# Attention units of a language-model tower: projection, values and down projection in other steps, the second input's transposes in another PSUM bank

## The chip, the cores and the metric

The kernel runs on one core of one Trainium2 chip. Its time is the device time of one launch in microseconds (us). A number is the median of several executions; the spans and rows below come from one profiled execution.

## The reference, cut to what matters

The model is a chain of stages on 8 sequences of 256 tokens with 192 features (float32): a token stage, a stage of 8 transformer layers, a channel attention with a mixture of experts, a last attention and a last expert stage. The first, second and fourth contain attention with 12 heads of 16 features. The 8-layer stage is what most of the time goes to:

```python
def _msa(xn, qw, qb, kw, kb, vw, vb):
    xh = xn.reshape(xn.shape[0], xn.shape[1], H, DH)
    q = jnp.einsum('bshd,hed->bshe', xh, qw) + qb
    k = jnp.einsum('bshd,hed->bshe', xh, kw) + kb
    v = jnp.einsum('bshd,hed->bshe', xh, vw) + vb
    scores = jnp.einsum('bshe,bthe->bhst', q, k) / jnp.sqrt(jnp.float32(DH))
    attn = jax.nn.softmax(scores, axis=-1)
    out = jnp.einsum('bhst,bthd->bshd', attn, v)
    return out.reshape(xn.shape[0], xn.shape[1], D)
for l in range(L):
    out = out + _msa(_layernorm(out, ln1_g[l], ln1_b[l]), qw[l], qb[l], kw[l], kb[l], vw[l], vb[l])
    h = _layernorm(out, ln2_g[l], ln2_b[l])
    h = jax.nn.gelu(h @ w1[l].T + b1[l], approximate=False)
    out = out + (h @ w2[l].T + b2[l])
```

The token stage and the last attention have one layer each, with a full projection matrix and an output projection; the token stage uses relu in its MLP, and the last attention has no MLP.

## The kernel before

All three attention stages are built by `attention_stage` with `kind` "tok", "vit" (the 8 layers) or "l1". A **unit** is one sequence of one layer: 8 units in tok and l1, 64 in vit. The five engines each run their own program, a list of bodies written out by hand: `body(i, c)` with six steps `s = 0 to 5`, one for each pair of heads. The units are staggered. In body `i`, step `s`, TensorE computes the scores of unit `i` (`scores`, for the row maxima), the transposed scores of unit `i-1` (`scores_t`, for the exponentials), the products with the values of units `i-1` and `i-2` (`weighted`), the output transposes of unit `i-2` (`output_t`), the MLP of units `i-2` and `i-3` (`mlp_input_t`, `mlp_up`, `mlp_down`) and the input transposes, the projection to queries and keys and the values of unit `i+1` (`input_t`, `project`, `values`). Engines run in program order; semaphores alone tie them together, so the order of the work is the text of the bodies.

The path of the queries and keys crosses every engine. `input_t` (TensorE) transposes the normalised input into PSUM bank 2, `input_scaled` (ScalarE) copies it to `xn`, `project` (TensorE) makes three tiles in bank 2, tile 2 in the half of the bank that tile 0 had, so it waits until both `low_parts` of tiles 0 and 1 are done. `high_parts` (ScalarE) and `low_parts` (VectorE) split each tile into two summands in `cq`. Then `stack_parts` on SyncE's DMA queue writes both to DRAM, waits for them, and reads them back in 12 transfers to the rows of `qs` and `ks`. The same queue carries `max_rows(u, hf)`, which brings the negated row maxima of half the heads through DRAM into `qs`; in SyncE's turn `i` the order is `max_rows(i-1, 1)`, `stack_parts(i+1)`, `max_rows(i, 0)`. `scores(i)` of step 0 waits for the 12 transfers of unit `i`, and `scores_t(i-1)` of step 0 for the maxima.

ScalarE also makes the exponentials (`exps`, Exp) and the MLP's activation (`hidden`, Gelu in vit); the two functions lie in different tables, and an ACT_TABLE_LOAD stands before the first use after the other one. `xn2` is the MLP's input, written by `mlp_input_scaled` from the transposes of `xh2`, which in vit went to bank 6, the bank of `weighted` and `values` too; banks 5 and 7 hold the MLP's up projection in turn, bank 5 its down projection.

## Time and profile before

| | |
|---|---|
| time, median of 3 runs (lowest to highest) | 3523.18 us (3520.49 to 3524.2) |
| the profiled execution: time, span | 3508.23 us, 3506.2 us |
| TensorE matmul busy | 2645.7 us (75% of the span) |
| VectorE busy | 1541.6 us (44%) |
| ScalarE busy | 1465.7 us (42%) |
| mean granted TensorE clock, share of full | 0.857 |
| DMA, mean over the span | 63 GB/s |

Busy time is the time in which an engine runs instructions; TensorE's includes the overlap of pipelined matmuls. The granted clock is the share of full speed that TensorE was given. The profiled execution is 15 us under the median of the runs.

### The profile page before, as it was taken

How to read it: one execution, taken by the hardware profiler on the slowest of the kernel's cores; microseconds unless marked ns; L12 is line 12 of the kernel's file. 1: busy time of each engine (PE TensorE's matmuls, PEld its weight loads, DVE VectorE, ACT ScalarE, POOL GpSimd, SP SyncE). 2: the span in 40 equal slices, each digit the busy share in tenths (PEclk: the TensorE clock that was granted, in tenths of full speed). 3: DMA queues.
4: the chain of work that ended last, by engine and by line, in shares of the span. 5: the costliest groups of instructions: out<-in, count | busy, mean ns of one | idle time of the engine just before them, and what ended most of it. 6: DMA issues, size and time to landing. Idle time of an engine off the chain costs nothing. (4 is left out here: it accounts for less than half of the span.)

```text
span 3506.2 us, 59216 instructions
## 1 busy us (share of the span) xinstructions
PE 2645.7 (75%) x17304; PEld 1973.1 (56%) x17304; DVE 1541.6 (44%) x4205; ACT 1465.7 (42%) x2997; POOL 525.2 (15%) x2089
## 2 busy tenths in 40 slices
PE   2677457888788888888888888888565873666998
PEld 1455335555565655555555555556334872445998
DVE  2354534454445445455444554444223544444221
ACT  0333125455545555455555555555231321333433
POOL 1021212221222222222122221222100000000000
PEclk8788759899989889899998998989785895777999
DMA  4331033333343333343233333332010422331000
GB/s 86 70 61 25 23 69 70 75 78 71 59 86 69 72 77 61 72 86 71 66 79 66 69 86 70 69 68 48 12 37 3 177 96 57 70 70 69 0 0 18
DMA packets 254757, 219.99 MB, mean 63 GB/s; under 512 B 73648, under 2 KB 246704, under 8 KB 254640
## 3 DMA queue, kind: packets, MB, share of 16 engines
q1 hardware_dynamic: 248880, 217.07, 27.5%
q0 software_dynamic: 768, 1.57, 0.4%
q8 instruction: 45, 0.74, 0.1%
q10 hardware_dynamic: 4992, 0.02, 0.1%
q14 instruction: 72, 0.59, 0.1%
HBM read 150.53 MB, written 68.03 MB: 62 GB/s over the span
## 5 line engine op out<-in xcount | busy, mean ns | idle before, releaser
L827 DVE TENSOR_REDUCE vit_mx<-vit_ps 128x4 f32<-128x1024 f32 x384 | 469.4, 1222 | 765.5 <-PE vit_ps L448 765.2
L656 ACT ACTIVATE vit_pt<-vit_ps 128x512 f32<-128x512 f32 x768 | 416.5, 597 | 196.2 <-PE vit_ps L469 194.7
L539 PE MATMUL vit_ps<-vit_xn,vit_w 128*128 128x256 f32 x1536 | 432.3, 430 | 34.0 <-DVE vit_yb L901 33.9
L469 PE MATMUL vit_ps<-vit_qs,vit_ks 64*128 64x256 f32 x1536 | 246.2, 320 | 233.3 <-DMA vit_qs<-negated_maxima 154.9
L539 PEld LDWEIGHTS vit_ps<-vit_xn,vit_w 128*128 128x128 f32 x1536 | 308.5, 215 | 164.8 <-DVE vit_yb L901 58.4
L469 PEld LDWEIGHTS vit_ps<-vit_qs,vit_ks 64*128 64x128 f32 x1536 | 162.3, 198 | 310.3 <-issue 157.4
L549 PE MATMUL vit_ps<-vit_w,vit_hid 128*128 128x192 f32 x1536 | 304.3, 344 | 0.6 <-ACT vit_hid L684 0.6
L489 PE MATMUL vit_ps<-vit_pt,vit_va 128*32 128x256 f32 x3072 | 268.1, 478 | 18.5 <-ACT vit_xn L675 18.5
L549 PEld LDWEIGHTS vit_ps<-vit_w,vit_hid 128*128 128x128 f32 x1536 | 262.0, 201 | 33.0 <-issue 31.9
L448 PE MATMUL vit_ps<-vit_ks,vit_qs 48*128 48x256 f32 x1536 | 207.8, 333 | 67.7 <-DMA vit_ks<-query_key_parts 65.3
L684 ACT ACTIVATE vit_hid<-vit_ps,vit_b 128x256 f32<-128x256 f32 x384 | 174.9, 472 | 169.6 <-PE vit_ps L539 168.8
L448 PEld LDWEIGHTS vit_ps<-vit_ks,vit_qs 48*128 48x128 f32 x1536 | 128.1, 191 | 162.4 <-issue 128.9
L359 POOL TENSOR_TENSOR x_stream<-x_stream,vit_att 128x384 f32 (+1 forms) x64 | 64.2, 1003 | 880.5 <-DVE vit_att L852 880.5
L81 POOL TENSOR_TENSOR vit_rt<-vit_rt 128x2 f32<-128x2 f32 x384 | 74.3, 193 | 630.2 <-DVE vit_rt L767 610.0
L489 PEld LDWEIGHTS vit_ps<-vit_pt,vit_va 128*32 128x32 f32 x3072 | 97.8, 126 | 118.2 <-issue 76.5
L820 DVE SCALAR_TENSOR_TENSOR vit_cq<-vit_ps,vit_cb,vit_cq 128x256 fp32r<-128x256 f32 x192 | 87.0, 481 | 166.3 <-ACT vit_cq L642 166.3
L649 ACT ACTIVATE vit_mt<-vit_ps 24x128 f32<-24x128 f32 x128 | 34.0, 266 | 293.9 <-PE vit_ps L459 287.5
L1784 ACT ACTIVATE ex_hid<-ex_ps,ex_b 128x256 f32<-128x256 f32 x192 | 91.0, 474 | 151.6 <-PE ex_ps L1730 151.6
L776 DVE TENSOR_SCALAR vit_xh<-x_stream,vit_mv,vit_rt 128x192 f32 (+1 forms) x256 | 121.2, 514 | 66.6 <-POOL vit_rt L87 66.6
L662 ACT ACTIVATE vit_ot<-vit_ps 128x256 f32<-128x256 f32 x192 | 73.6, 383 | 153.9 <-PE vit_ps L489 153.9
L1743 PE MATMUL ex_ps<-ex_w,ex_hid 128*128 128x192 f32 x768 | 129.8, 326 | 0.0
L418 PE MATMUL vit_ps<-vit_xn,vit_wc 128*128 128x256 f32 x384 | 122.3, 429 | 5.0 <-DVE vit_cq L820 3.0
(366 smaller groups left out, 4693.6 us busy)
## 6 DMA issues: line engine op xcount, KB each, us to landing
query_key_parts<-vit_cq SPq DMA_DIRECT2D x128, 384.0 KB, 2.8
vit_qs<-query_key_parts SPq DMA_DIRECT2D x384, 96.0 KB, 3.0
vit_ks<-query_key_parts SPq DMA_DIRECT2D x384, 96.0 KB, 4.0
moe_w<-in_moe_w_dram SPq DMA_DIRECT2D x16, 768.0 KB, 4.5
moe_w<-in_moe_w_dram SPq DMA_DIRECT2D x16, 576.0 KB, 5.0
query_key_parts<-tok_cq SPq DMA_DIRECT2D x16, 384.0 KB, 3.0
vit_w<-in_vit_w_dram SPq DMA_DIRECT2D x8, 768.0 KB, 4.1
query_key_parts<-l_cq SPq DMA_DIRECT2D x16, 384.0 KB, 2.8
```

Of the source, the lines that this page charges most:

```text
L418: last = mm(out, wc[:, 0, m, :], xn[:, m % 2, :], start=True, stop=True)
L448: last = mm(ps[:, a, t * S:(t + 1) * S], qs[r:r + MROW, c, p, t * P:(t + 1) * P], ks[r:r + MROW, c, k_slot(p), :], start=True, stop=True)
L469: last = mm(ps[:, 3 + a, t * S:(t + 1) * S], ks[r:r + SLOT, c, k_slot(p), t * P:(t + 1) * P], qs[r:r + SLOT, c, p, :], start=True, stop=True)
L489: last = mm(ps[32 * j:32 * j + 32, 6, 0:S], va[:, c, t, hd, :], pt[:, hd, t, :], start=(t == 0), stop=(t == T - 1), skip_group_check=True)
L539: last = mm(ps[:, 5 + 2 * ((m + 1) % 2), 0:S], w1[:, c, m * P:(m + 1) * P], xn2[:, c, :], start=(c == 0), stop=(c == 1))
L549: last = mm(ps[:, 5, t * D:(t + 1) * D], hid[:, m, t * P:(t + 1) * P], w2[:, m, :], start=(m == 0), stop=(m == FC - 1))
L656: go(pt[:, hd, :, :].rearrange("p t s -> p (t s)"), ps[:, 3 + a, :], ACT.Exp, scale=SCALE).then_inc(p_ready, 1)
L684: go(hid[:, m, :], ps[:, 5 + 2 * ((m + 1) % 2), 0:S], ACT.Relu if tok else ACT.Gelu, bias=b1[:, m:m + 1]).then_inc(h_ready, 1)
L776: last = v.tensor_scalar(dst[:, t, :], src(t), mv[:, n, t, 0:1], rt[n][:, 3, t:t + 1], ALU.subtract, ALU.mult)
L827: v.tensor_reduce(mx[:, p // HALF, p % HALF, :], ps[:, 0:2, :].rearrange("p a (t s) -> p (a t) s", t=T), AX.X, ALU.max).then_inc(mx_done, 1)
L1743: last = mm(ps[:, 2 + 2 * (j % 2) + t, 0:D], hid[:, j % 2, q, t * P:(t + 1) * P], w[:, q, :], start=(q == 0), stop=(q == FC - 1))
L1784: go(hid[:, j % 2, q, :], ps[:, q % 2, 0:S], func, bias=bias).then_inc(h_read, 1)
```

## The change

No work is added or removed. Only the order inside the bodies changes, the waits that the new order asks for, and the bank of `mlp_input_t` in vit.

```diff
@@ TensorE
 def values(u):
-    wait_from(pe, oT_ready, (u - 2) * GROUPS + 1)
+    wait_from(pe, oT_ready, (u - 2) * GROUPS + 2)
 def weighted(u, c, g):
-    if g == 1:
+    if g > 0:
+        pe.wait_ge(oT_ready, u * GROUPS + g)
+    if g == 2:
         pe.wait_ge(v_ready, upto(u + 3))
-        if vit:
-            wait_from(pe, xn2_ready, 2 * u)
-    if g == 2:
-        pe.wait_ge(oT_ready, u * GROUPS + 2)
 def mlp_input_t(u):
     pe.wait_ge(xhat2_ready, u + 1)
-    if vit:
-        pe.wait_ge(v_ready, upto(u + 4))
-    else:
+    if tok:
         wait_from(pe, y_read, u)
-    transposes(xh2, 6 if vit else 5).then_inc(xT2_done, 1)
+    transposes(xh2, 7 if vit else 5).then_inc(xT2_done, 1)
@@ TensorE, body
             if back2:
                 weighted(i - 2, c2, 2)
-            if vit and back3:
-                mlp_up(i - 3, range(2, FC))
             if nxt:
                 input_t(i + 1)
-            if tok and back3:
-                mlp_up(i - 3, range(0, FC))
+            if mlp and back3:
+                mlp_up(i - 3, range(2 if vit else 0, FC))
         if s == 1:
+            if nxt:
+                project(i + 1, (0, 1))
             if back2:
                 output_t(i - 2)
             if nxt:
-                project(i + 1, (0, 1))
+                project(i + 1, (2,))
             if vit and back1:
                 scores_t(i - 1, c1, s)
         if s == 2:
-            if nxt:
-                project(i + 1, (2,))
             if proj and back2:
                 normed_t(i - 2)
...
         if s == 3:
-            if nxt:
-                values(i + 1)
             if now:
                 max_t(i, 0)
             if proj and back2:
                 project_out(i - 2)
             if mlp and back3:
-                mlp_down(i - 3, 1, range(0, FC // 2))
+                mlp_down(i - 3, 1)
         if s == 4:
+            if back1:
+                weighted(i - 1, c1, 1)
             if vit and back2:
                 mlp_input_t(i - 2)
-            if mlp and back3:
-                mlp_down(i - 3, 1, range(FC // 2, FC))
-            if back1:
-                weighted(i - 1, c1, 1)
-        if s == 5 and vit and back2:
-            mlp_up(i - 2, range(0, 2))
+        if s == 5:
+            if nxt:
+                values(i + 1)
+            if vit and back2:
+                mlp_up(i - 2, range(0, 2))
@@ ScalarE, body
-            if tok and back1:
+            if not vit and back1:
                 exps(i - 1, 0)
             if back2:
                 out_t(i - 2, 2)
-            if vit and back3:
-                hidden(i - 3, range(2, FC))
             if nxt:
                 input_scaled(i + 1)
-            if tok and back3:
-                hidden(i - 3, range(0, FC))
-            if not tok and back1:
+            if mlp and back3:
+                hidden(i - 3, range(2 if vit else 0, FC))
+            if nxt:
+                high_parts(i + 1, (0, 1))
+            if vit and back1:
                 exps(i - 1, 0)
         if s == 1:
             if nxt:
-                high_parts(i + 1, (0, 1))
+                high_parts(i + 1, (2,))
             if back1:
                 exps(i - 1, 1)
         if s == 2:
             if back1:
                 exps(i - 1, 2)
-            if nxt:
-                high_parts(i + 1, (2,))
...
         if s == 4:
-            if vit and back2:
-                mlp_input_scaled(i - 2)
             if back1:
                 exps(i - 1, 4)
                 out_t(i - 1, 1)
+            if vit and back2:
+                mlp_input_scaled(i - 2)
@@ VectorE, body
+        if s == 4 and vit and back2:
+            output_normed(i - 2)
         if now:
             maxima(i, s)
+        if s == 1 and nxt:
+            low_parts(i + 1, (0, 1))
         if s == 1 and back2:
             output(i - 2)
         if s == 1 and nxt:
-            low_parts(i + 1, (0, 1))
-        if s == 2 and nxt:
             low_parts(i + 1, (2,))
...
-        if s == 3 and nxt:
-            values(i + 1, (c + 1) % COPIES)
-        if s == 3 and vit and back2:
-            output_normed(i - 2)
         if s == 3 and proj and back2:
             projected(i - 2)
-        if s == 4 and later:
+        if s == 3 and later:
             input_stats(i + 2)
-        if s == 4 and tok and back3:
+        if s == 4 and mlp and back3:
             mlp_out(i - 3)
-        if s == 5 and vit and back3:
-            mlp_out(i - 3)
+        if s == 5 and nxt:
+            values(i + 1, (c + 1) % COPIES)
         if s == 5 and later:
             input_normed(i + 2)
```

TensorE in vit, from the end of step 0 to step 2, before. `vit_pt` is `weighted`, `vit_w1` is `mlp_up`, `vit_xh` is `input_t`, `vit_ks` into `vit_ps` is `scores`, `vit_ot` is `output_t`, `vit_wc` is `project`, `vit_qs` into `vit_ps` is `scores_t`:

```order
L489 MATMUL vit_ps<-vit_pt,vit_va 32x256 x8
L539 MATMUL vit_ps<-vit_xn2,vit_w1 128x256 x8
L397 MATMUL vit_ps<-ident,vit_xh 128x128
L397 MATMUL vit_ps<-ident,vit_xh 64x128
...
L448 MATMUL vit_ps<-vit_ks,vit_qs 128x256 x4
L502 MATMUL vit_ps<-ident,vit_ot 128x128 x6
L418 MATMUL vit_ps<-vit_xn,vit_wc 128x256 x2
L469 MATMUL vit_ps<-vit_qs,vit_ks 128x256 x4
L448 MATMUL vit_ps<-vit_ks,vit_qs 128x256 x4
L469 MATMUL vit_ps<-vit_qs,vit_ks 128x256 x4
L418 MATMUL vit_ps<-vit_xn,vit_wc 128x256
```

The same place of the changed kernel:

```order
L487 MATMUL vit_ps<-vit_pt,vit_va 32x256 x8
L397 MATMUL vit_ps<-ident,vit_xh 128x128
L397 MATMUL vit_ps<-ident,vit_xh 64x128
...
L535 MATMUL vit_ps<-vit_xn2,vit_w1 128x256 x8
L448 MATMUL vit_ps<-vit_ks,vit_qs 128x256 x4
L418 MATMUL vit_ps<-vit_xn,vit_wc 128x256 x2
L500 MATMUL vit_ps<-ident,vit_ot 128x128 x6
L418 MATMUL vit_ps<-vit_xn,vit_wc 128x256
L469 MATMUL vit_ps<-vit_qs,vit_ks 128x256 x4
L448 MATMUL vit_ps<-vit_ks,vit_qs 128x256 x4
L469 MATMUL vit_ps<-vit_qs,vit_ks 128x256 x4
```

The input transposes went ahead of the eight up projection matmuls, the first two projection tiles ahead of the output transposes, and the third tile ahead of three groups of scores.

ScalarE in vit, steps 0 to 2, before. `vit_xn` is `input_scaled`, `vit_hid` is `hidden`, `vit_pt` is `exps` and `vit_cq` is `high_parts`:

```order
L684 ACTIVATE vit_hid<-vit_ps,vit_b1 128x256 x4
L633 ACTIVATE vit_xn<-vit_ps,vit_ln1 128x256
L633 ACTIVATE vit_xn<-vit_ps,vit_ln1 64x256
L656 ACT_TABLE_LOAD
L656 ACTIVATE vit_pt<-vit_ps 128x512 x2
L642 ACTIVATE vit_cq<-vit_ps,vit_cb 128x256 x2
L656 ACTIVATE vit_pt<-vit_ps 128x512 x4
L642 ACTIVATE vit_cq<-vit_ps,vit_cb 128x256
```

The same place of the changed kernel:

```order
L626 ACTIVATE vit_xn<-vit_ps,vit_ln1 128x256
L626 ACTIVATE vit_xn<-vit_ps,vit_ln1 64x256
L677 ACTIVATE vit_hid<-vit_ps,vit_b1 128x256 x4
L635 ACTIVATE vit_cq<-vit_ps,vit_cb 128x256 x2
L649 ACT_TABLE_LOAD
L649 ACTIVATE vit_pt<-vit_ps 128x512 x2
L635 ACTIVATE vit_cq<-vit_ps,vit_cb 128x256
L649 ACTIVATE vit_pt<-vit_ps 128x512 x4
```

The high parts of tiles 0 and 1 now run ahead of the table load and of the first pair of exponentials, the high part of tile 2 ahead of the second and third pair.

## Rows read from the trace of the kernel before

**Rows 1.** Busy time by stretch: vit, then l1; engines, granted clock, DMA share, GB/s.

```profile
core 0 of [0], span 3506.2 us
...
440.00:2490.00 2050.00, 1672.96 (x11136) 1167.87 (x11136) 982.64 (x2744) 1049.44 (x2045) 424.90 (x1661) 0.89 0.33 70
2930.00:3200.00 270.00, 168.39 (x1096) 112.62 (x1096) 109.46 (x274) 83.39 (x188) 18.85 (x97) 0.72 0.28 58
```

**Rows 2.** The line of `maxima` in vit: 384 instructions, six to a unit.

```profile
L827 DVE TENSOR_REDUCE vit_mx<-vit_ps x384: 1210/1225/1226, 464.7 to 2432.9; 128x4 f32<-128x1024 f32 x192
```

**Rows 3.** TensorE, one vit unit: start, us, engine, line, tensors, [idle before, releaser].

```profile
1512.72 0.80 PE L469 MATMUL vit_ps<-vit_qs,vit_ks 64*128 64x256 f32 x4 [2.51 <-DMA vit_qs<-negated_maxima]
...
1515.72 4.30 PE L539 MATMUL vit_ps<-vit_xn,vit_w 128*128 128x256 f32 x16
...
1520.39 0.51 PE L448 MATMUL vit_ps<-vit_ks,vit_qs 48*128 48x256 f32 x4
1520.83 0.88 PE L502 MATMUL vit_ps<-ident,vit_ot 128*128 128x128 f32 x6
1521.57 1.13 PE L418 MATMUL vit_ps<-vit_xn,vit_wc 128*128 128x256 f32 x4
...
1526.09 0.70 PE L418 MATMUL vit_ps<-vit_xn,vit_wc 128*128 128x256 f32 x2
1526.72 1.07 PE L489 MATMUL vit_ps<-vit_pt,vit_va 128*32 128x256 f32 x16
...
1529.87 0.50 PE L448 MATMUL vit_ps<-vit_ks,vit_qs 48*128 48x256 f32 x4
...
1540.90 0.50 PE L448 MATMUL vit_ps<-vit_ks,vit_qs 48*128 48x256 f32 x4 [1.05 <-DMA vit_ks<-query_key_parts]
1543.93 0.56 PE L469 MATMUL vit_ps<-vit_qs,vit_ks 64*128 64x256 f32 x4 [2.53 <-DMA vit_qs<-negated_maxima]
```

**Rows 4.** ScalarE, the same unit, in order of time.

```profile
1520.50 1.02 ACT L633 ACTIVATE vit_xn<-vit_ps,vit_ln 128x256 f32<-128x256 f32 x2
1521.53 1.28 ACT L656 ACT_TABLE_LOAD   x1
1522.83 1.08 ACT L656 ACTIVATE vit_pt<-vit_ps 128x512 f32<-128x512 f32 x2
1523.80 0.84 ACT L642 ACTIVATE vit_cq<-vit_ps,vit_cb 128x256 fp32r<-128x256 f32 x2
...
1526.94 0.47 ACT L642 ACTIVATE vit_cq<-vit_ps,vit_cb 128x256 fp32r<-128x256 f32 x1
```

**Rows 5.** VectorE, the same unit.

```profile
1524.91 0.88 DVE L820 SCALAR_TENSOR_TENSOR vit_cq<-vit_ps,vit_cb,vit_cq 128x256 fp32r<-128x256 f32 x2 [1.86 <-ACT vit_cq L642]
...
1527.55 0.48 DVE L820 SCALAR_TENSOR_TENSOR vit_cq<-vit_ps,vit_cb,vit_cq 128x256 fp32r<-128x256 f32 x1 [0.64 <-ACT vit_cq L642]
...
1539.21 1.27 DVE L776 TENSOR_SCALAR vit_xh<-x_stream,vit_mv,vit_rt 128x192 f32 x2 [0.55 <-POOL vit_rt L87]
```

**Rows 6.** SyncE's DMA queue, the same unit: start, time to issue, transfers.

```profile
1528.06 0.38 SPq L279 DMA_DIRECT2D query_key_parts<-vit_cq  x1
1531.07 2.72 SPq L287 DMA_DIRECT2D vit_qs<-query_key_parts  x6
...
1536.76 0.32 SPq L292 DMA_DIRECT2D negated_maxima<-vit_mt  x1
1541.05 1.45 SPq L298 DMA_DIRECT2D vit_qs<-negated_maxima  x2
```

**Rows 7.** Busy time and granted clock (third from the end), start of the unit.

```profile
1512.00:1516.00 4.00, 3.28 (x22) 1.57 (x23) 0.00 (x0) 0.41 (x2) 0.00 (x0) 0.50 0.02 5
```

**Rows 8.** TensorE in one l1 unit, step 1.

```profile
3062.96 1.27 PE L469 MATMUL l_ps<-l_qs,l_ks 64*128 64x256 f32 x4 [0.49 <-ACT l_pt L656]
...
3065.50 2.43 PE L421 MATMUL l_ps<-l_xn,l_wc 128*128 128x256 f32 x8
```

**Rows 9.** TensorE in one tok unit, step 0.

```profile
190.93 0.47 PE L459 MATMUL tok_ps<-ident,tok_nm 128*128 128x128 f32 x1 [2.83 <-DVE tok_nm L838]
```

More of the change, by code:

```diff
@@ L672, in mlp_input_scaled @@
                 for c, k in KC:
-                    src, dst = ps[0:k, 6 if vit else 5, c * S:(c + 1) * S], xn2[0:k, c, :]
+                    src, dst = ps[0:k, 7 if vit else 5, c * S:(c + 1) * S], xn2[0:k, c, :]
                     if vit:
```

## The prediction, made before the changed kernel had run

> **What bounds the kernel now.** I read the stretches first. Of 3506 us, vit takes about 2050, with TensorE busy 1673 us (82%) at a granted clock of 0.89; l1 takes 270 at 0.72 [rows 1]. So no engine is full. The line of the maxima, six to a unit, runs from 464.7 to 2432.9 us in vit: 1968.2 us over 383 gaps, 30.8 us a unit [rows 2]. Then I read one vit unit engine by engine. TensorE starts the `scores_t` of step 0 at 1512.72 and those of the next unit at 1543.93, 31.2 us later. The reader is to see where TensorE stands at the unit's end: 1.05 us until `vit_ks` has landed, then 2.53 us until the maxima in `vit_qs` have [rows 3]. Both come over SyncE's queue, so the end of a unit is set by a chain and not by TensorE's work.
>
> Followed back from 1543.93, the chain is: the maxima's last transfers issued at 1541.05, their first at 1536.76, behind the 12 transfers of `stack_parts` that begin at 1531.07, 3.0 us after the low parts left at 1528.06 [rows 6]. These wait for the low part of tile 2, 1527.55 to 1528.03 [rows 5], this for its high part, 1526.94 to 1527.41 [rows 4], this for the third projection tile at 1526.09 [rows 3]. That tile waits for the low parts of tiles 0 and 1, 1524.91 to 1525.79 [rows 5], these for the high parts, 1523.80 to 1524.64, which stand behind the table load (1.28) and a pair of exponentials [rows 4]. Their tiles began at 1521.57, because `input_scaled` ended at 1521.52 [rows 3, 4], and that waited for transposes behind 4 us of up projection. The chain closes through `scores_t` of step 0, which the rest of TensorE's step 0 follows. From low part to the next `scores_t` it is 15.90 us (1528.03 to 1543.93), from `scores_t` (1512.72) to low part 15.31: together 31.2, the unit.
>
> **The change, part by part.** It alters the second half of that chain only. I keep 1512.72 and lay out the rows again.
>
> 1. *Input transposes ahead of `mlp_up`.* Both are still done by 1520.39, when the scores of step 1 start [rows 3]: the same work, nothing gained. But `input_scaled` (1.02 us) now runs beside the up projection and is off the path.
> 2. *Tiles 0 and 1 ahead of the output transposes.* They start in their place, at 1520.83 instead of 1521.57 [rows 3]: 0.74 earlier, done 1.13 later at 1521.96.
> 3. *High parts ahead of the table load.* They start at about 1522.0 and take 0.84, to 1522.84, against 1524.64: 1.80 earlier. The table load follows (start to start with the next instruction 1.30), so the first exponentials begin at 1524.14 instead of 1522.83 [rows 4]: 1.31 us later.
> 4. *Low parts ahead of `output`.* With the 0.27 us that lay between high and low part, 1523.11 to 1523.99. The third tile then runs 1524.05 to 1524.75; TensorE waits about a microsecond for it, its transposes being done.
> 5. *High part of tile 2 behind one pair of exponentials, not three.* ScalarE is free for it 0.97 us after the pair begins (1522.83 to 1523.80 now [rows 4]), at 1525.11; before it was 1526.94. **1.83 us earlier**, and so is all behind it: the low part would end at 1526.20, the maxima would land at 1542.10.
>
> *Is TensorE there in time?* This cover has to be checked. The second `scores_t` of step 1 waits for exponentials until 1525.2, the one of step 2 until about 1526.6 (high part to 1525.5, then a second pair of 1.08), so `weighted` starts near 1526.9 instead of 1526.72, and step 3 at 1530.05 instead of 1529.87 (3.15 us between them [rows 3]). From there to the end of the work took 9.98 us (1529.87 to 1540.90 less the wait of 1.05). TensorE arrives at 1540.0; the maxima land at 1542.1. There are 1.6 us to spare, and a few tenths more where `mlp_out` a step earlier and `mlp_up`'s own waits shorten. If this cover were gone, each us late would count in full.
>
> *Values to step 5, down projection in one piece, bank 7.* These move TensorE's work between steps 3 and 5, inside the same 1.6 us of cover: 0. The new wait of `weighted` for `oT_ready` and the later one of `values` ask for `out_t` copies made a step before; behind `values` only the first two up projection chunks queue. SyncE's queue holds the same transfers; `max_rows(i, 0)` needs its transpose, now nearer in step 3, only when the 12 transfers are issued, 5 us later. 0.
>
> *The clock.* Of vit's time (1 - 0.89) / 0.5 = 22% ran at the lower level, 1.2 GHz [rows 1]; it lies behind the waits at the unit's end: clock 0.50 from 1512 to 1516 [rows 7]. That is 6.8 us of a unit against 18% idle, 5.6 us. If the slow time fell with the idle (1.83 of 5.6), 2.2 us would run at full speed and save at most 1.1. From the other side: the new wait for the third tile may itself bring a slow stretch, costing 0.3. I take 0.4, below the middle, since the long wait of 2.5 us stays.
>
> So vit: the first three units fill the pipeline, 60 follow: 60 x (1.83 + 0.4) = 134 us.
>
> *l1.* Tiles start 2.54 us after `scores_t` [rows 8]; without the transposes between, and the 0.49 us wait for exponentials which now come first on ScalarE, about 1.8 earlier; the high part of tile 2 no longer follows two pairs of exponentials, up to 1.2 more. Between 1.8 and 3.0, I take 2.4, x 7 units = 17 us.
>
> *tok.* Here step 0 waits 2.83 us for VectorE, at the end of its step 5 [rows 9]; `values` (0.62 us) is put ahead of that. What the projection gains this takes back: 0, between -1 and +1 us for 5 units.
>
> **Sum:** 134 + 17 + 0 = 151 us. Against the profiled execution, 3508.2 - 151 = 3357; the runs' median is 15 us above it, 3523.2 - 151 = **3372 us**.
>
> The table load now stands on the path (step 3), so its price matters. Row: 1.30 us from its start to the next activation, the load itself 1.28 [rows 4]. The Trainium skill (ScalarE: Activation LUTs, section "What ACT_TABLE_LOAD costs") gives 1283 ns for the load and 1380 ns of drain, 2.66 us for a switch. The first half agrees with the row; of the drain the row shows nothing, the activation before ended at 1521.52 and the load began at 1521.53. By the page the path would be 1.36 us longer than by the row wherever the drain does not hide; that is a rival below.
>
> **The rivals.**
> - *Forecast, 64%:* the chain shortens by 1.5 to 2.7 us a unit with the clock. With l1 this spans 3341 to 3416.
> - *More, 13%:* shorter waits free the clock in most units: 3 us a unit, 3523 - 180 - 17 = 3326. For it: 6.8 slow us a unit are there to be won. Against: the 2.53 us wait stays as it is.
> - *Half, 11%:* late exponentials hold TensorE. They come 1.31 us later and TensorE's three waits in steps 1 and 2 add up, so that 1 us a unit is left: 3523 - 60 - 17 = 3446. Against: the 1.6 us of cover.
> - *A load on the path costs more, 4%:* if behind the high parts 1.36 us more show, 0.47 us a unit are left: 3523 - 28 - 17 = 3478. This is the outcome by the page's figure; the row speaks against it.
> - *Nothing, 3%:* the maxima or another chain is late at the same time: 3523. Against: on rows 6 the maxima wait for the queue alone.
> - *Slower, 5%:* `input_t` now stands ahead of `mlp_up`, and TensorE can't go round it. `xh` was ready at 1540.48 [rows 5] and was wanted behind the up projection; now it is wanted 3.0 us behind `scores_t` (1512.72 to 1515.72 [rows 3]), at 1545.1, and VectorE has `values` ahead (0.62). Four microseconds are left. If `input_normed` came 4 + 2.2 us late or more, all of it falls on the path; at 7 us late that is 0.8 us a unit, 3571. Against: VectorE is busy 48% of vit.
>
> **How the numbers follow.** The point is that of the forecast. The range 3325 to 3430 holds the forecast and most of the "more" case and leaves out the others, about two in ten. No change can be told within 0.2% (7 us): faster 0.92, same 0.03, slower 0.05.
>
> **What would show it.** Right: vit's maxima 28.3 to 29.3 us a unit; tiles 0 and 1 directly behind the scores of step 1; ACT_TABLE_LOAD behind two `high_parts`; low part of tile 2 about 13.5 us behind `scores_t` of step 0 instead of 15.3; the 1.05 us wait for `vit_ks` gone or small, the one for `vit_qs` still near 2.5. Wrong: a wait of `mlp_up` or `input_t` in step 0 on `xh`; waits of `scores_t` on `vit_pt` that add to more than 3 us; a granted clock in vit under 0.89; tok units longer than before.

## The result, and the profile after

| | before | after |
|---|---|---|
| median of the runs of this comparison (lowest to highest) | 3521.84 us (3520.18 to 3524.2) | 3322.77 us (3313.94 to 3365.87) |
| profiled execution, span | 3506.2 us | 3328.7 us |
| mean granted clock | 0.857 | 0.858 |

The ratio is 0.9426, with a 95% interval of 0.9392 to 0.946: faster, as forecast, but the median lies 49 us under the point and 2 us under the range's lower end. One of the four runs after, 3365.87 us, is in a slower state and is left out of the ratio; the other three lie between 3313.94 and 3330.55. From span to span it is 177.5 us against the 151 of the sum. Another 22 us of the 49 are no part of the sum: the profiled execution stood 15 us under the median of its runs before, and stands 8 us over it after. So the profiled execution, 3330.55, lies inside the range, and 2 us outside it is less than the runs differ by; what is worth explaining is the 26 us between the sum and the spans.

The line of engines on the page of the kernel after:

```profile
PE 2621.0 (79%) x17304; PEld 1987.3 (60%) x17304; DVE 1494.5 (45%) x4205; ACT 1454.5 (44%) x2997; POOL 531.2 (16%) x2089
```

The line of the maxima in the kernel after, by tile (count, ns minimum/median/maximum, first and last start in us); it answers to [rows 2]:

```profile
L818 DVE TENSOR_REDUCE vit_mx<-vit_ps x384: 1211/1224/1226, 462.0 to 2278.1; 128x4 f32<-128x1024 f32 x192
L818 DVE TENSOR_REDUCE l_mx<-l_ps x48: 1211/1224/1225, 2788.2 to 2987.5; 128x4 f32<-128x1024 f32 x48
L818 DVE TENSOR_REDUCE tok_mx<-tok_ps x48: 1210/1221/1225, 71.7 to 325.2; 128x4 f32<-128x1024 f32 x48
```

In vit they run over 1816.1 us instead of 1968.2: 152.1 gained, 28.45 us a unit. The same line ran from 2940.8 to 3164.8 in l1 before, 224.0 us, now 199.3: 24.7 gained. In tok it was 72.7 to 327.9, 255.2 us, now 253.5: 1.7. Together that is 178.5 us, which covers the 177.5.

The stretches after, in the columns of [rows 1] (vit, l1):

```profile
440.00:2300.00 1860.00, 1620.12 (x10998) 1164.74 (x11002) 929.55 (x2723) 1027.56 (x2023) 422.53 (x1636) 0.89 0.37 77
2750.00:3020.00 270.00, 176.24 (x1120) 115.71 (x1120) 122.92 (x303) 84.85 (x193) 19.48 (x101) 0.72 0.30 64
```

The granted clock of vit is 0.89 as in [rows 1], and that of l1 0.72. By these means the clock gave nothing. The units say otherwise. ("Full clock" below is a granted clock of 1.0, 2.4 GHz; "slow" is the lower level, 1.2 GHz, 0.50.) TensorE's rows of one unit after (start and busy time in us; [idle before <- what it waited for]):

```profile
1297.12 0.50 PE L448 MATMUL vit_ps<-vit_ks,vit_qs 48*128 48x256 f32 x4
1297.55 1.13 PE L418 MATMUL vit_ps<-vit_xn,vit_wc 128*128 128x256 f32 x4
1298.52 0.82 PE L500 MATMUL vit_ps<-ident,vit_ot 128*128 128x128 f32 x6
1300.86 0.70 PE L418 MATMUL vit_ps<-vit_xn,vit_wc 128*128 128x256 f32 x2 [1.52 <-DVE vit_cq L811]
...
1304.17 1.93 PE L487 MATMUL vit_ps<-vit_pt,vit_va 128*32 128x256 f32 x16
1306.03 3.91 PE L545 MATMUL vit_ps<-vit_w,vit_hid 128*128 128x192 f32 x12
1309.87 0.51 PE L448 MATMUL vit_ps<-vit_ks,vit_qs 48*128 48x256 f32 x4
...
1318.90 0.51 PE L469 MATMUL vit_ps<-vit_qs,vit_ks 64*128 64x256 f32 x4
1319.60 1.07 PE L487 MATMUL vit_ps<-vit_pt,vit_va 128*32 128x256 f32 x16
...
1321.09 3.62 PE L535 MATMUL vit_ps<-vit_xn,vit_w 128*128 128x256 f32 x16
1324.64 0.50 PE L448 MATMUL vit_ps<-vit_ks,vit_qs 48*128 48x256 f32 x4
```

The order is the new one: tiles 0 and 1 right behind the scores of step 1, tile 2 behind a wait of 1.52 us. Behind that wait `weighted` takes 1.93 us and the down projection 3.91; the same work takes 1.07 and 2.22 at full clock. At the unit's end nothing waits for the maxima, and step 0 runs at full clock: 5.74 us from `scores_t` to the scores of step 1, where [rows 3] show 7.67 (1512.72 to 1520.39). Now another unit of the same execution:

```profile
725.06 0.70 PE L418 MATMUL vit_ps<-vit_xn,vit_wc 128*128 128x256 f32 x2 [1.45 <-DVE vit_cq L811]
...
729.15 2.22 PE L545 MATMUL vit_ps<-vit_w,vit_hid 128*128 128x192 f32 x12
...
743.26 0.80 PE L469 MATMUL vit_ps<-vit_qs,vit_ks 64*128 64x256 f32 x4 [2.48 <-DMA vit_qs<-negated_maxima]
...
744.40 1.94 PE L487 MATMUL vit_ps<-vit_pt,vit_va 128*32 128x256 f32 x16
...
747.17 4.88 PE L535 MATMUL vit_ps<-vit_xn,vit_w 128*128 128x256 f32 x16
751.99 0.51 PE L448 MATMUL vit_ps<-vit_ks,vit_qs 48*128 48x256 f32 x4
```

Here step 2 runs at full clock, TensorE comes 2.48 us before the maxima, and step 0 takes 8.73 us. The stretches of the kernel after that hold the slow part of the first unit, its step 0, and the slow part of the second (the clock is the third number from the end):

```profile
1303.00:1310.00 7.00, 7.00 (x34) 5.28 (x36) 2.68 (x13) 1.86 (x4) 2.33 (x12) 0.54 0.67 189
1316.00:1323.00 7.00, 7.00 (x54) 5.28 (x53) 3.46 (x8) 5.31 (x11) 1.20 (x3) 1.00 0.02 4
738.00:752.00 14.00, 11.24 (x58) 7.57 (x56) 2.88 (x8) 5.79 (x12) 0.70 (x1) 0.76 0.08 11
```

So a unit has **two places for its slow stretch**, and they differ in worth: in step 0 it lies on the chain that sets the unit, in step 2 beside SyncE's 12 transfers. I cut 57 units of vit in each profiled execution at the low part of tile 2 and took two durations from TensorE's rows: step 0 (`scores_t` to the scores of step 1; 5.6 to 6.2 us at full clock, 7.2 to 8.9 when slow) and step 2 (`weighted` to the next scores; 3.15 us at full clock, 4.4 to 6.0 when slow, from 3.9 in e5). Times and waits are means over the 57 units.

| kernel | ratio to before | us a unit | wait for the maxima | units with slow step 0 alone | slow step 2 alone | both | neither |
|---|---|---|---|---|---|---|---|
| before | 1 | 31.26 | 2.51 | 43 | 0 | 14 | 0 |
| after | 0.9426 | 28.52 | 1.39 | 18 | 35 | 4 | 0 |
| e1, input transposes first | 0.9947 | 31.00 | 2.73 | 57 | 0 | 0 | 0 |
| e2, projection order | 0.9618 | 29.38 | 0.13 | 0 | 53 | 4 | 0 |
| e3, back half | 1.0021 | 31.20 | 2.6 | 35 | 1 | 21 | 0 |
| e4, front half (e1 + e2) | 0.9557 | 29.11 | 0.83 | 22 | 31 | 2 | 2 |
| e5, before, end filled | 0.9765 | 30.00 | 0.11 | 0 | 29 | 0 | 28 |
| e6, after, step 1 filled | 0.9575 | 29.45 | 2.36 | 40 | 10 | 4 | 3 |
| e7, after, both filled | 0.9277 | 27.86 | 0.19 | 1 | 6 | 0 | 50 |
| e8, after, exponentials first | 0.9493 | 28.90 | 0.53 | 0 | 52 | 5 | 0 |
| e9, after, end filled | 0.962 | 29.18 | 0.05 | 0 | 46 | 0 | 11 |
| e10, after, values in step 3 | 0.9452 | 28.30 | 1.30 | 13 | 28 | 1 | 15 |
| e11, front half, both filled | 0.952 | 28.88 | 0.09 | 0 | 17 | 0 | 40 |
| e12, after, both filled, smaller | 0.9284 | 27.60 | 0.82 | 3 | 9 | 0 | 45 |

Before, all 57 units have the slow stretch in step 0, 14 of them a second one in step 2. After, 35 have it in step 2 alone and take 27.6 us, and 22 still have it in step 0 and take 29.9.

### The profile page after: what moved, and what is told of

It reads as the page before. It is cut to its first block and busy times, and to the rows that moved or that the text cites. A ratio compares the mean times of both kernels' runs of the same rounds, so it can differ in the third digit from the quotient of the medians.

```text
span 3328.7 us, 59152 instructions
## 1 busy us (share of the span) xinstructions
PE 2621.0 (79%) x17304; PEld 1987.3 (60%) x17304; DVE 1494.5 (45%) x4205; ACT 1454.5 (44%) x2997; POOL 531.2 (16%) x2089
## 5 line engine op out<-in xcount | busy, mean ns | idle before, releaser
L535 PE MATMUL vit_ps<-vit_xn,vit_w 128*128 128x256 f32 x1536 | 377.9, 398 | 2.7 <-ACT vit_xn L668 2.7
L545 PE MATMUL vit_ps<-vit_w,vit_hid 128*128 128x192 f32 x1536 | 324.8, 369 | 0.6 <-ACT vit_hid L677 0.6
L535 PEld LDWEIGHTS vit_ps<-vit_xn,vit_w 128*128 128x128 f32 x1536 | 292.7, 202 | 52.0 <-issue 4.1
L545 PEld LDWEIGHTS vit_ps<-vit_w,vit_hid 128*128 128x128 f32 x1536 | 296.6, 222 | 43.0 <-issue 41.9
L418 PEld LDWEIGHTS vit_ps<-vit_xn,vit_wc 128*128 128x128 f32 x384 | 64.5, 195 | 128.8 <-DVE vit_cq L811 113.2
L397 PE MATMUL vit_ps<-ident,vit_xh 128*128 128x128 f32 (+1 forms) x512 | 96.3, 318 | 46.4 <-DVE vit_xh L767 46.0
```

The costliest lines, as they stand in the source:

```text
L397: last = tr(ps[0:k, bank, c * S + t * P:c * S + (t + 1) * P], src[:, t, c * P:c * P + k], ident[:, :])
L418: last = mm(out, wc[:, 0, m, :], xn[:, m % 2, :], start=True, stop=True)
L535: last = mm(ps[:, 5 + 2 * ((m + 1) % 2), 0:S], w1[:, c, m * P:(m + 1) * P], xn2[:, c, :], start=(c == 0), stop=(c == 1))
L545: last = mm(ps[:, 5, t * D:(t + 1) * D], hid[:, m, t * P:(t + 1) * P], w2[:, m, :], start=(m == 0), stop=(m == FC - 1))
```

## The experiments

Each batch (e1 to e4, e5 to e8, e9 to e11, e12) ran on one chip with runs of the kernel before; ratios are to those, and ratios of two batches stand beside each other only with that in mind. First the change in parts.

**e1: the input transposes ahead of the up projection, alone.**

```diff
-            if vit and back3:
-                mlp_up(i - 3, range(2, FC))
             if nxt:
                 input_t(i + 1)
-            if tok and back3:
-                mlp_up(i - 3, range(0, FC))
+            if mlp and back3:
+                mlp_up(i - 3, range(2 if vit else 0, FC))
```

(with `input_scaled` moved in the same way on ScalarE)

> The kernel before with one part of the change: in step 0 of vit the input transposes and their copy go ahead of the last four up projection chunks. Theory (order of the chain): the projection still stands behind the output transposes, which end where the copy ended before, so nothing is gained: 3515 to 3530 us, time over that of before 0.998 to 1.002. Rival (the copy's place is what counts): about 0.8 us a unit from the projection's earlier start, 50 us, 0.985.

Measured: 3499.11 us against 3517.91, ratio 0.9947 (0.9927 to 0.9967). This is between the expectation and its rival. From the first projection tiles to the third the unit lost 0.73 us (3.80 instead of 4.53). That isn't step 2 of the sum: the two tiles started 0.19 us later behind the scores of step 1 (1.37 instead of 1.18). It is ScalarE, where the copy no longer stands between `hidden` and the table load, so that the high parts start 2.87 us behind these scores instead of 3.41. Together the chain from the scores of step 1 to the low part lost 0.56 us. But the wait for the maxima grew from 2.51 to 2.73, and step 0 stayed slow in every unit, 0.2 us longer. What is left is 0.26 us a unit.

**e2: the order of projection, high and low parts, alone.**

```diff
+            if nxt:
+                project(i + 1, (0, 1))
             if back2:
                 output_t(i - 2)
             if nxt:
-                project(i + 1, (0, 1))
+                project(i + 1, (2,))
```

(with the high and low parts in the same order, the first exponentials of l1 ahead of the high parts)

> The kernel before with the projection's part of the change alone: tiles 0 and 1 ahead of the output transposes, tile 2 in step 1, the high parts ahead of the table load and the exponentials, the low parts ahead of the output (and in l1 the first exponentials first). Tiles 0 and 1 still wait for the input's copy, so of the 1.7 us that the change took out of the chain 0.7 are missing. Theory: 1.0 us a unit in vit, 20 to 25 us in l1, and what the clock adds (0 to 1 us a unit): 3380 to 3440 us, 0.960 to 0.977. Rival (steps 3 to 5 bring the gain): within 0.5% of before.

Measured: 3382.59 us, 0.9618 (0.9582 to 0.9654), inside the expectation. This part carries the change: vit has 106.5 of its 152.1 us from it (1861.7 us between first and last maxima), l1 has 21.3 of its 24.7 us from it (202.7 us between first and last maxima), and in vit the slow stretch moves to step 2 in 53 of 57 units, the wait for the maxima being 0.13 us.

**e3: values, down projection, bank 7, alone.**

```diff
         if s == 3:
-            if nxt:
-                values(i + 1)
...
-    transposes(xh2, 6 if vit else 5).then_inc(xT2_done, 1)
+    transposes(xh2, 7 if vit else 5).then_inc(xT2_done, 1)
```

(with the rest of the change outside steps 0 to 2)

> The kernel before with the rest of the change alone: values in step 5, the down projection in one piece, the second input's transposes in bank 7, the VectorE work of steps 3 to 5 in its new places. Theory (the chain over SyncE's queue sets the end of a unit): 0, between -5 and +5 us, 0.998 to 1.002. Rival (TensorE's later half set when the clock falls): 0.5 to 1 us a unit, 0.98 to 0.99.

Measured: 3522.48 us, 1.0021 (1.0003 to 1.0038): no gain, as forecast for a TensorE that waits 2.5 us at the unit's end anyway.

**e4: e1 and e2 together.**

```diff
+            if nxt:
+                input_t(i + 1)
...
+            if nxt:
+                project(i + 1, (0, 1))
```

(the two diffs above, nothing of e3)

> The two parts of steps 0 to 2 together, without the rest: the changed kernel less values in step 5, the down projection in one piece and bank 7. Theory: all of the gain, 3310 to 3340 us, 0.94 to 0.95. Rival (the back half keeps TensorE in time for the shorter chain): TensorE comes late to step 0, 20 to 60 us of the 200 are missing, 0.95 to 0.965.

Measured: 3367.43 us, 0.9557 (0.9514 to 0.9599): the expectation missed, its rival held. The full change is at 0.9426. So the back half, worth nothing on the kernel before, is worth 1.3% on top of the front half (0.6 us a unit in vit, 29.11 to 28.52). What it takes away stands in TensorE's waits, from 570 to 2200 us (us in total, times, longest), here of e4:

```profile
PE vit_ps L469 <- DMA vit_qs<-negated_maxima: 48.5, 28, 3.3
PE vit_ps L539 <- DVE vit_yb L897: 31.1, 56, 0.6
PE vit_ps L489 <- ACT vit_xn L673: 15.6, 56, 0.3
```

and of the kernel after:

```profile
PE vit_ps L418 <- DVE vit_cq L811: 85.1, 57, 1.5
PE vit_ps L469 <- DMA vit_qs<-negated_maxima: 79.1, 46, 4.1
```

The waits of step 4 for ScalarE's copy out of bank 6 and of step 5 for VectorE's read of bank 5, 46.7 us in 56 units, are gone. In e4 they make TensorE late at the unit's end, where only half of the units still wait for the maxima.

Then the clock. The theory of this batch was that the slow stretches are what the waits leave behind, so that work in place of a wait would give the time back. Extra multiplications of the identity into a bank that is free at that moment, which nothing reads, take the place of a wait; they leave what is computed as it is.

**e5: the kernel before with the wait at the unit's end filled.**

```diff
+    if p == 0:
+        wait_from(pe, p_ready, u * H - 1)
+        for _ in range(10):
+            mm(ps[:, 3, 0:P], ident[:, :], ident[:, :], start=True, stop=True)
```

(in `scores_t`, ahead of the wait for the maxima)

> The kernel before, and between the scores and the transposed scores of step 0 ten extra matmuls (identity by identity, 128 x 128) into bank 3, where TensorE waits 2.5 us for the maxima anyway; their results are overwritten. In the profile of before no vit unit ran its step 0 at full clock: 7.7 us from scores_t to the next scores, where the changed kernel's units with a granted clock of 1.0 take 5.74. Theory (the long wait at the end of a unit brings the lower clock, and that is on the chain): 5.7 to 6.5 in most units, 1.0 to 1.9 us a unit off, 3400 to 3460 us, 0.967 to 0.983. Rival (the lower clock comes with the place in the program or from elsewhere): 7.5 or more stays, 0.998 to 1.01.

Measured: 3448.51 us against 3536.05, 0.9765 (0.9719 to 0.9811), inside the expectation. At least 2.5 us of useless work in every unit make the kernel 1.9 to 2.8% faster. The filling stands in tok and l1 too, but between first and last maxima vit gains 63.3 us, tok 7.6 and l1 0.1. In TensorE's rows of e5 the filling stands where the wait was, and the work of step 0 behind it is at full clock:

```profile
1313.89 2.50 PE L466 MATMUL vit_ps<-ident 128*128 128x128 f32 x20
1316.31 0.51 PE L473 MATMUL vit_ps<-vit_qs,vit_ks 64*128 64x256 f32 x4
...
1317.01 1.07 PE L493 MATMUL vit_ps<-vit_pt,vit_va 128*32 128x256 f32 x16
```

Step 0 to the scores of step 1 falls from 7.70 to 5.78 us, no unit has it slow; 0.5 us of this is given back at the unit's end. In 10 of the 57 units the filling itself ran slow and took 3.8 to 4.1 us: there the slow stretch lies in the useless work.

**e6: the kernel after with the new wait of step 1 filled.**

```diff
             if back2:
                 output_t(i - 2)
+            if vit and back2:
+                for _ in range(6):
+                    mm(ps[:, 5, 0:P], ident[:, :], ident[:, :], start=True, stop=True)
             if nxt:
                 project(i + 1, (2,))
```

> The changed kernel and, in vit, six extra matmuls (identity by identity, 128 x 128) into bank 5 between the output transposes and projection tile 2, where TensorE waits 1.5 us for the low parts; results overwritten. In its fast units the slow stretch lies right behind this wait (the products with the values 1.93 instead of 1.07 us, the first down projection 3.9 instead of 2.2). Theory (this wait brings it): it vanishes from there, TensorE reaches the next step 0 two to three us earlier and then waits there for the maxima, which may bring the slow stretch to step 0 instead: between 0.98 and 1.01 of the changed kernel, 3260 to 3355 us. Rival (the slow stretch has no effect anywhere but in step 0, and stays away from it): same as the changed kernel within 0.5%, 3305 to 3340 us.

Measured: 3393.55 us, 0.9575 (0.9513 to 0.9637), slower than the kernel after (0.9426) and by more than expected: the direction was right, the size above the range. Its unit, in TensorE's rows:

```profile
1290.84 1.50 PE L578 MATMUL vit_ps<-ident 128*128 128x128 f32 x12
...
1296.54 2.22 PE L545 MATMUL vit_ps<-vit_w,vit_hid 128*128 128x192 f32 x12
...
1310.60 0.80 PE L469 MATMUL vit_ps<-vit_qs,vit_ks 64*128 64x256 f32 x4 [2.47 <-DMA vit_qs<-negated_maxima]
...
1311.73 1.94 PE L487 MATMUL vit_ps<-vit_pt,vit_va 128*32 128x256 f32 x16
```

With step 2 at full clock (in 43 of 57 units) TensorE is early at the unit's end, waits 2.47 us, and pays there. All 57 units wait for the maxima (2.36 us), 44 have step 0 slow. It is the state of the kernel before, brought back, with the shorter chain.

**e7: both filled.** (The additions of e5 and e6 on the kernel after.)

```diff
+        for _ in range(10):
+            mm(ps[:, 3, 0:P], ident[:, :], ident[:, :], start=True, stop=True)
...
+                for _ in range(6):
+                    mm(ps[:, 5, 0:P], ident[:, :], ident[:, :], start=True, stop=True)
```

> The changed kernel with both fillings: six extra matmuls ahead of tile 2 and ten ahead of the transposed scores of step 0. Theory: step 0 at full clock in nearly all units (5.74 us), a unit of about 27.4 to 27.7 us in all of vit instead of 28.4: 3260 to 3300 us, 0.926 to 0.937 of before. Rival (the ten matmuls, about 2.2 us, are late in units in which TensorE does not wait): no better than the changed kernel, 3315 to 3350 us.

Measured: 3282.14 us (3278.32 to 3286.37), 0.9277 (0.9239 to 0.9314), as expected, faster than both kernels. 50 of 57 units have no slow stretch. The stretch of vit in e7:

```profile
440.00:2300.00 1860.00, 1747.95 (x13178) 1333.02 (x13176) 947.36 (x2793) 1033.26 (x2043) 431.80 (x1665) 0.97 0.38 77
```

**e8: the kernel after with the first exponentials ahead of the high parts.**

```diff
-            if nxt:
-                high_parts(i + 1, (0, 1))
             if vit and back1:
                 exps(i - 1, 0)
+            if nxt:
+                high_parts(i + 1, (0, 1))
```

> The changed kernel with one thing taken back: in vit, ScalarE makes the first pair of exponentials, and so the table load, ahead of the high parts of tiles 0 and 1, as before. They then start about when the pair ends: the load no longer waits for the projection. Theory: high parts 1.2 to 1.3 us later than in the changed kernel, all of the chain behind them too, 60 units: 3390 to 3430 us, 0.964 to 0.975 of before. Rival (only the place of tile 2's high part and of the projection count): within 20 us of the changed kernel.

Measured: 3356.38 us, 0.9493 (0.9455 to 0.9532): 0.7% above the kernel after, less than expected and more than the rival had. ScalarE's rows of e8 and the third tile on TensorE:

```profile
1303.14 1.28 ACT L649 ACT_TABLE_LOAD   x1
1304.43 1.08 ACT L649 ACTIVATE vit_pt<-vit_ps 128x512 f32<-128x512 f32 x2
1305.40 0.84 ACT L635 ACTIVATE vit_cq<-vit_ps,vit_cb 128x256 fp32r<-128x256 f32 x2
```

```profile
1307.45 0.70 PE L418 MATMUL vit_ps<-vit_xn,vit_wc 128*128 128x256 f32 x2 [2.69 <-DVE vit_cq L811]
```

The third tile comes 1.17 us later in the unit (4.45 us behind the first two, not 3.28), and the wait for it is 2.69 us instead of 1.5. But behind it step 2 is slow in all 57 units, TensorE is late, and step 0 is slow in only 5: 5.86 us instead of 6.60 on average. 0.74 of the 1.17 us are paid back there.

**e9: only the wait at the unit's end filled, on the kernel after.** (The addition of e5.)

```diff
+        for _ in range(10):
+            mm(ps[:, 3, 0:P], ident[:, :], ident[:, :], start=True, stop=True)
```

> The changed kernel with ten extra 128 x 128 identity matmuls into the unused bank 3 between scores and scores_t of step 0 (all three kinds), and none ahead of the third projection tile: the fourth of the four combinations. Theory (a unit has two waits of 1.5 to 2.5 us behind which TensorE slows, one at the end of the unit, whose slow stretch lies on the path, and one in step 2, whose slow stretch lies in cover): with only the wait at the unit's end filled, step 0 takes 5.7 to 5.8 us in all units and the slow stretch stays in step 2, where it costs little; 27.7 to 28.1 us a unit, ratio to before 0.928 to 0.938, near the kernel with both fillings (0.928). Rival (both waits have to go, because the slow stretch of step 2 makes TensorE late at step 0 once the other is gone): low part to scores_t of step 0 grows to 16.6 us or more with no wait for the maxima, 28.5 us a unit or more, ratio 0.943 or above.

Measured: 3386.43 us against 3520.26, 0.962 (0.9594 to 0.9645). The theory as I had put it falls, its rival holds: a slow stretch in step 2 costs nothing only while TensorE has time to spare. The down projection of step 2 in two units of e9, one of the slow kind and one of the other:

```profile
1278.99 3.67 PE L549 MATMUL vit_ps<-vit_w,vit_hid 128*128 128x192 f32 x12
...
1476.81 2.22 PE L549 MATMUL vit_ps<-vit_w,vit_hid 128*128 128x192 f32 x12
```

The 2.5 us of filling, where the kernel after waits 1.39 on average, have used up what TensorE had to spare; a shorter filling at this place alone was not run. The 46 units with step 2 slow take 29.59 us, the 11 without 27.47. From low part to the next `scores_t` it is 17.5 us, with no wait for the maxima: TensorE sets the unit.

**e10: the kernel after with the values back in step 3** (TensorE and VectorE, and their waits).

```diff
     if s == 3:
+        if nxt:
+            values(i + 1)
...
-        if nxt:
-            values(i + 1)
```

> The changed kernel with the values back in step 3 (TensorE and VectorE) and the waits that go with that place; the second input's transposes stay in bank 7 and the down projection in one piece. It asks which piece of the back half is worth something on top of the front half (0.956 without the back half, 0.943 with it). Theory (the bank: the products of step 4 and the up projection of step 5 no longer wait for ScalarE's copies out of bank 6): as the changed kernel, ratio 0.939 to 0.947. Rival (the place of the values: 0.6 us of TensorE's work and a VectorE instruction ahead of the score transposes of step 3): ratio 0.951 to 0.958, as the front half alone.

Measured: 3326.38 us, 0.9452 (0.942 to 0.9484), as expected. The place of the values is not what the back half gains by; by subtraction it is what is left of it, bank 7 with the places of `mlp_input_t` and `mlp_out` and the down projection in one piece. These were not run apart.

**e11: the front half with both fillings.** (The additions of e7 on e4.)

```diff
+        for _ in range(10):
+            mm(ps[:, 3, 0:P], ident[:, :], ident[:, :], start=True, stop=True)
...
+                for _ in range(6):
+                    mm(ps[:, 5, 0:P], ident[:, :], ident[:, :], start=True, stop=True)
```

> The front half alone (input transposes and projection moved; values, down projection and bank as before) with both fillings. It asks whether the back half works through the clock or through TensorE's waits. Theory (through waits: in steps 4 and 5 TensorE waits 0.3 and 0.6 us for ScalarE's copy out of bank 6 and so comes late to step 0, which filling can't mend): step 0 takes 5.8 us in all units, but low part to scores_t of step 0 stays at 16.3 to 16.8 us with no wait for the maxima; 28.1 to 28.6 us a unit, ratio 0.935 to 0.945, above the changed kernel with both fillings (0.928). Rival (through the clock alone): as that kernel, 0.926 to 0.931.

Measured: 3350.4 us, 0.952 (0.9494 to 0.9547), above both expectations. No unit has step 0 slow, yet low part to `scores_t` takes 17.2 us without a wait for the maxima. The waits of the back half stand there in full:

```profile
PE vit_ps L543 <- DVE vit_yb L904: 31.1, 56, 0.6
PE vit_ps L493 <- ACT vit_xn L680: 15.6, 56, 0.3
```

Filling cannot mend a TensorE that is late; it makes it later, since e4 waits only 0.83 us where the filling takes 2.5. With the waits of the back half gone (e7) the same fillings give 0.9277, and a unit 27.86 us instead of 28.88.

**e12: both filled, six multiplications at the unit's end.** If ten are more than the wait needs, fewer give time back. Against e7:

```diff
-        for _ in range(10):
+        for _ in range(6):
             mm(ps[:, 3, 0:P], ident[:, :], ident[:, :], start=True, stop=True)
```

> The changed kernel with both fillings, the one at the unit's end cut from ten matmuls to six. With ten it takes 2.5 us of TensorE's time; the quietest units are 27.12 us long and in them TensorE waits for nothing at the unit's end, so TensorE's filled work sets them. With six the filling is 1.0 us shorter and a wait for the maxima of up to 1 us comes back. Theory (a wait of 1 us ahead of step 0 leaves the clock alone in nearly all units, and the maxima land a few tenths earlier than TensorE reached them): step 0 stays at 5.8 us in over 50 of 57 units, 27.4 to 27.9 us a unit, ratio 0.922 to 0.930. Rival (the slow stretch comes back behind the shorter wait): step 0 above 6 us in a third of the units or more, over 28.2 us a unit, ratio 0.937 or above.

Measured: 3259.72 us against 3513.6, 0.9284 (0.9262 to 0.9306). A unit is 27.60 us instead of 27.86, the wait for the maxima back at 0.82 us, step 0 slow in 3 units. By the ratios it equals e7, as expected; these two are the best versions found.

## Why the prediction was wrong, point by point

Of the 26 us between the sum and the spans, vit has 18 (152.1 against 134), l1 8, tok 2, and 1 us went elsewhere.

**Steps 1 to 5: right.** The first unit shown above, counted from the scores of step 1, beside the forecast counted from 1520.39. ScalarE, VectorE and SyncE of that unit:

```profile
1298.81 0.84 ACT L635 ACTIVATE vit_cq<-vit_ps,vit_cb 128x256 fp32r<-128x256 f32 x2 [1.11 <-PE vit_ps L418]
1299.67 1.28 ACT L649 ACT_TABLE_LOAD   x1
1300.96 1.08 ACT L649 ACTIVATE vit_pt<-vit_ps 128x512 f32<-128x512 f32 x2
1301.94 0.48 ACT L635 ACTIVATE vit_cq<-vit_ps,vit_cb 128x256 fp32r<-128x256 f32 x1
```

```profile
1302.56 0.48 DVE L811 SCALAR_TENSOR_TENSOR vit_cq<-vit_ps,vit_cb,vit_cq 128x256 fp32r<-128x256 f32 x1 [0.88 <-ACT vit_cq L635]
```

```profile
1303.07 0.38 SPq L279 DMA_DIRECT2D query_key_parts<-vit_cq  x1
...
1316.04 1.43 SPq L298 DMA_DIRECT2D vit_qs<-negated_maxima  x2
```

| behind the scores of step 1 | forecast | measured |
|---|---|---|
| high parts of tiles 0 and 1 | 1.6 | 1.69 |
| third tile | 3.66 | 3.74 |
| first exponentials | 3.75 | 3.84 |
| high part of tile 2 | 4.72 | 4.82 |
| end of its low part | 5.81 | 5.92 |
| last transfers of the maxima issued | 18.83 | 18.92 |

Over the 57 units the three parts of the chain from the scores of step 1 to the low part changed by -0.75 (1.18 to 0.43), -1.25 (4.53 to 3.28) and +0.25 us (1.99 to 2.24): -1.75, against 1.83 forecast. 60 times 1.75 are 105 us of the 110 in the sum for it. The 60 itself was 3 too many: the 57 units give 156.2 us between low parts, and with the other six it is 156.1, so that outside the 57 nothing was gained.

**The clock, 0.4 us a unit: this step failed.** Step 0 went from 7.70 to 6.60 us on average, -1.10; low part to `scores_t` grew by 0.12, so the term is near 1.0, more than twice 0.4. That was the upper bound I gave (1.1), but for a wrong reason, so that its nearness is luck. I let the slow time fall with the idle time. It didn't fall as a share, the clock stayed at 0.89: it changed its place. I also entered the new wait for the third tile only as a possible cost of 0.3. It is the source of the gain: it draws the slow stretch to step 2, TensorE gets late by about what it had to spare, the wait for the maxima goes, and step 0 runs at full clock. e6 fills that wait and loses 1.5 points of the ratio; e5 fills the other wait on the kernel before and gains 2.3% (1.9 to 2.8) with none of the change. So both directions are shown. "The long wait of 2.5 us stays" was wrong too: it is 1.39 us on average, 2.5 in the units with step 0 slow and 0.7 in the others.

**"Is TensorE there in time?": right about the maxima, wrong about the cover.** I had TensorE 1.6 us early. `weighted` started 7.05 us behind the scores of step 1 (forecast 6.5), but the scores of step 3 12.75 us behind, not 9.7, since both pieces between ran at the lower level. `scores_t` followed at 21.78 us without a wait, when the maxima were forecast to land at 21.7. Their transfers were issued at 18.92 us, and before it was 2.88 us from there to `scores_t` (1541.05 to 1543.93), which makes 21.80. The cover was used to the last tenth.

**Values, down projection, bank 7, "0": right alone (e3), wrong in the change.** I reasoned inside the 1.6 us of cover and named "a few tenths more" where waits shorten. They are 0.83 us a unit, and with the cover gone they count: 0.9557 to 0.9426, 1.3%, some 46 us, and 0.6 us a unit in vit's 57 units. In the sum of the unit they are not a term of their own; they are why low part to `scores_t` grew by only 0.12 us.

**l1, 17 us: too small.** 24.7 measured, 3.2 us a unit over the 47 gaps (3.5 over the 7 units of the sum), where I had bounds of 1.8 and 3.0. 21.3 of it come with the order of the projection alone (e2: 202.7 us between first and last maxima of l1). TensorE's rows of a unit of l1 after, then the stretches of step 1 before and after (clock third from the end):

```profile
2896.50 0.59 PE L448 MATMUL l_ps<-l_ks,l_qs 48*128 48x256 f32 x4
2896.93 0.40 PE L469 MATMUL l_ps<-l_qs,l_ks 64*128 64x256 f32 x4
2897.40 1.96 PE L421 MATMUL l_ps<-l_xn,l_wc 128*128 128x256 f32 x8
```

```profile
3062.00:3066.00 4.00, 3.51 (x16) 2.90 (x15) 1.48 (x3) 1.39 (x4) 0.00 (x0) 0.50 0.01 2
```

```profile
2896.00:2900.00 4.00, 3.93 (x25) 2.89 (x23) 1.23 (x1) 1.19 (x4) 0.00 (x0) 0.91 0.01 3
```

`scores_t` of step 1 now starts 0.43 us behind the scores and takes 0.40 us. In [rows 8] it began at 3062.96, took 1.27, and the tiles came 2.54 us behind its start; here they come 0.47 behind it. That is 2.07 earlier, and with the wait of 0.49 ahead of it 2.56. I had counted only the transposes (1.34) and the wait (0.49), 1.8. The missing part is `scores_t` itself, and it has two halves. About 0.4 us is its second pair, which had stood behind the exponentials too. The other 0.4 is the clock: the four matmuls in one go take 0.80 us slow and 0.40 at full clock, and step 1 ran at 0.50 before and at 0.91 in this unit. By the same clock the eight matmuls of the tiles take 1.96 us instead of 2.43. Before, the 2.5 us from the start of this `scores_t` are at 0.50 in 5 of the 6 units that can be read this way; after, in 1 of 5; in e2, in none of 5. So the mis-sized term is the 1.8, and the sum for l1 had no clock in it at all; the mean clock of l1, 0.72 before and after, hides that too. **tok**: 0 forecast, 1.7 us gained of 255.

**The rivals.** *More* (3 us a unit, 3326) came nearest. It put the gain in the clock, and what I held against it, that the 2.53 us wait stays, was the error above. But its mechanism, "shorter waits free the clock in most units", isn't what happened either: step 0 was freed in 35 of 57 units because step 2 took the slow stretch over. *A load on the path* (3478): 1.29 us from the load to the next activation (1299.67 to 1300.96), as in [rows 4], no more. The Trainium skill (ScalarE: Activation LUTs, section "What ACT_TABLE_LOAD costs") adds a drain; it shows in no row. *Half*: the exponentials did come late as forecast, and the unit did not grow by it; taking that back (e8) made it 0.4 us longer. *Nothing* and *slower*: among TensorE's waits after, from 570 to 2200 us, none is for `xh`.

**The signs and the range.** Two signs held that could not show the error: 28.3 to 29.3 us a unit by vit's maxima (28.45), and a clock in vit not under 0.89. Two did show it: the wait for the maxima is 1.39 us on average, not near 2.5, and the low part of tile 2 comes 12.5 us behind `scores_t` of step 0 (6.60 + 5.92), not 13.5. In the forecast's span, 2.7 us a unit with l1 at 17 is 3344, not 3341 (3523 - 162 - 17); nothing hangs on it.

What stays open: why 22 of 57 units keep the slow stretch in step 0 after the change. In the whole of vit after, step 0 is slow in all 21 units whose wait for the maxima is over 2.2 us and in 1 of the 18 with 0.5 to 1.5 us; but in e4 it is slow in 7 of the 8 with 0.5 to 1.5 us, so the length of this wait alone doesn't settle it. The two kinds come in rows of units (19 in succession with step 0 at full clock), which fits a slow step 0 leaving step 2 fast and TensorE early, and so the next wait long; what starts such a row was not found. Nor was it shown what makes step 2 slow in 14 units before and in 29 of e5, where no wait for the third tile stands ahead of it.

## What to carry to other kernels

Where an engine's clock drops behind waits, a wait has two prices, its length and the slow stretch behind it, and the second is paid wherever that stretch lies: look for it unit by unit, not in the mean of the clock, which was 0.89 before and after while 1.1 us a unit moved off the path. Slack at the unit's end is one account for all edits: an edit worth nothing while the slack lasts (e3) was worth 0.6 us a unit (e4 against the change) to 1.0 (e11 against e7) when others had used the slack up; the waits that it took away were 0.83. And before filling a wait with work, ask where the next wait stands: filling one of two lost 1.5 to 2 points of the ratio (e6, e9), filling both gained 1.5.

## What the runs showed of the hardware that was not expected

Useless matrix multiplications in place of a wait made two kernels faster: 2.8 us of them a unit on average on the kernel before, 0.9765; 4.0 us a unit on the kernel after, from 0.9426 to 0.9277, at a clock of 0.97 instead of 0.89. A slow step 0 costs up to 3.1 us (8.8 against 5.74), a slow step 2 about 2.0 (5.13 on average in the kernel after, against 3.15). In e9 TensorE has in nearly every unit no wait but the one of 1.5 us for the third tile (82.3 of 86.9 us of its waits from 570 to 2200), and the clock of 46 of 57 units still falls behind it.
